# Query, key and value projections of six local-attention layers: one fp32 matmul, or three in float32r halves

**Profile.** The page is one execution under the profiler, slowest core; times in us unless marked ns, Lnnn a source line. Parts: engine busy times, 40 slices in busy tenths (PEclk is TensorE's granted clock), DMA queues, the critical chain, the costliest instruction groups (busy, mean ns, idle before and its releaser), DMA issues. The chain is left out here.

```text
span 3772.0 us, 71455 instructions
## 1 busy us (share of the span) xinstructions
PE 3516.9 (93%) x23687; PEld 2353.7 (62%) x23687; DVE 2421.7 (64%) x4609; ACT 2174.1 (58%) x5796; POOL 1562.7 (41%) x1286
## 2 busy tenths in 40 slices
PE   7969999999999999999999999999999979899998
PEld 4746666666666666666666666666666648666666
DVE  4557667656676666676666766666666535476776
ACT  2436556566565565565655655566656524377776
POOL 2436445444454454454544544455544415200010
PEclk9989999999999999999999999999999989799999
DMA  0010000000000000000000000000000010000000
GB/s 26 0 50 1 2 2 1 24 7 2 2 1 24 7 2 2 1 24 7 2 2 2 23 7 2 2 2 7 7 2 2 1 36 1 1 1 1 0 0 11
DMA packets 20691, 27.78 MB, mean 7 GB/s; under 512 B 4909, under 2 KB 16995, under 8 KB 19555
## 3 DMA queue, kind: packets, MB, share of 16 engines
q1 hardware_dynamic: 20323, 22.86, 2.0%
HBM read 21.81 MB, written 1.05 MB: 6 GB/s over the span
## 5 line engine op out<-in xcount | busy, mean ns | idle before, releaser
L1177 POOL TENSOR_TENSOR loc_qk<-loc_qk,loc_t 128x512 f32<-128x512 f32 x384 | 491.9, 1281 | 1052.1 <-DVE loc_ss L1002 1024.1
L632 PE MATMUL bank<-loc_wqkv,loc_xs 128*128 (+1 forms) x1152 | 635.5, 649 | 30.0 <-POOL loc_xs L1162 14.6
L892 ACT ACTIVATE loc_ex<-loc_sm,loc_mx 128x160 f32<-128x160 f32 (+1 forms) x1536 | 624.2, 413 | 0.9 <-DVE loc_mx L1055 0.8
L670 PE MATMUL bank<-loc_pT,loc_V 128*64 128x128 f32 x3072 | 580.9, 297 | 2.7 <-ACT loc_pTb L868 2.7
L998 DVE TENSOR_TENSOR loc_qk<-bank,loc_tab 128x512 f32<-128x512 f32 x384 | 259.1, 675 | 448.9 <-ACT loc_sq L843 441.9
L1184 POOL TENSOR_TENSOR loc_qk<-loc_qk,loc_rn 128x512 f32<-128x512 f32 x384 | 398.4, 1068 | 224.3 <-DVE loc_rn L151 224.3
L1202 POOL TENSOR_TENSOR loc_ex<-loc_ex,loc_rr 128x1024 f32<-128x1024 f32 (+1 forms) x192 | 425.6, 2217 | 116.4 <-DVE loc_rr L1032 92.7
L876 ACT ACTIVATE loc_OT<-bank 128x512 f32<-128x512 f32 x192 | 114.2, 595 | 548.7 <-PE bank L673 507.9
L670 PEld LDWEIGHTS bank<-loc_pT,loc_V 128*64 128x64 f32 x3072 | 289.0, 137 | 139.8 <-issue 75.6
L843 ACT ACTIVATE loc_sq<-bank 128x512 f32<-128x512 f32 x384 | 226.8, 597 | 235.4 <-PE bank L632 215.8
L673 PE MATMUL bank<-loc_pTb,loc_V 32*64 32x32 f32 x2304 | 343.8, 229 | 0.0
(11 more groups left out here) (238 smaller groups left out, 6382.6 us busy)
## 6 DMA issues: line engine op xcount, KB each, us to landing
loc_wqkv<-L_ffn_Wqkv SPq DMA_DIRECT2D x6, 1536.0 KB, 6.6
loc_wo<-L_ffn_Wo SPq DMA_DIRECT2D x6, 512.0 KB, 4.0
loc_w<-L_ffn_W SPq DMA_DIRECT2D x6, 341.0 KB
moe_w<-L_ffn_W SPq DMA_DIRECT2D x1, 1024.0 KB
out<-otok SPq DMA_DIRECT2D x4, 256.0 KB, 2.5
cst<-shape_tables SPq DMA_DIRECT2D x1, 827.0 KB, 4.6
loc_w<-L_ffn_W SPq DMA_DIRECT2D x6, 128.0 KB
C_wq<-L_xattn_W_q SPq DMA_DIRECT2D x1, 512.0 KB, 3.5
```

Of the source, the lines that this page charges most:

```text
L632: nc.tensor.matmul(bank[:, :], xs[:, j % 2, :], rhs, start=True, stop=True).then_inc(full, 1)
L670: last = nc.tensor.matmul(bank[lo:hi, i * P:(i + 1) * P], V[:, jk, h, :], pT[:, 2 * r + e, i, :], start=True, stop=(jk == 0))
L892: last = nc.scalar.activation(ex[:, jt % 2, i, 0:w], sm[:, i, 0:w], ACT.Exp, bias=mx[:, i:i + 1], accum_out=rs[:, i:i + 1])
L1177: chain.link(g.tensor_tensor(x, x, t2[:, s, :, :], ALU.add))
```

**Old kernel.**

| what | before |
|---|---|
| measured runs | 3788.05, 3795.83, 3776.86 us |
| profiled execution, span | 3772.0 us |
| mean granted TensorE clock | 0.956 |
| PE busy over the span | 93% |
| DVE, ACT, POOL busy over the span | 64%, 58%, 41% |
| PE busy in 1500 to 2000 us, inside the local layers | 479.89 of 500 us |
| POOL busy in the same stretch | 245.40 of 500 us |
| PE waits of over 1 us in all, 500 to 2500 us | 82.9 us together |

**Computes.**

```python
def attn_layer(x, Wqkv, qs, ksc, Wo):
    qkv = x @ Wqkv
    q, k, v = jnp.split(qkv, 3, -1)
    ...
    q = l2norm(q) * qs
    k = l2norm(k) * ksc
    ...
    out = local_attention(q, k, v)
    ...
    return out @ Wo
...
for i in range(DEPTH):
    x = attn_layer(shift_tokens(x), Wqkv[i], q_scale[i], k_scale[i], Wo[i]) + x
    x = ffn_layer(shift_tokens(x), ln_g[i], ln_b[i], W1[i], b1[i], W2[i], b2[i]) + x
```

**Patch.** The layer's projection weights are loaded to one buffer `wraw`, and GpSimd splits them in six chunks into a high half `wh` (rounded to float32r) and a low half `wl` (the rest). The shifted tokens are split in the same way, into `xh` and `xl`. Each projection becomes three accumulating matmuls, xh by wh, xh by wl and xl by wh. The halves have one buffer for all layers, so GpSimd's split of a layer waits, for the two value chunks, until the last value projections of the layer before are done. The scales share memory with `ex` now.

```diff
-        wqkv = b_("wqkv", [P, 2, 3 * H * DH])
+        wraw = b_("wraw", [P, 3 * H * DH])
+        wh, wl = b_("wh", [P, 3 * H * DH], F32R), b_("wl", [P, 3 * H * DH], F32R)
...
-        xs = b_("xs", [P, 2, P])
+        xh, xl = b_("xh", [P, 2, P], F32R), b_("xl", [P, 2, P], F32R)
+        xs = b_("xs", [P, P])
...
-                    sp.wait_ge(sq_in, l * (4 * NT * B) + 1)
-                    load_qkv(sp, l + 1, (l + 1) % 2)
+                    sp.wait_ge(wl_in, 6 * l + 6)
+                    load_qkv(sp, l + 1)
...
                     if s == 0:
-                        if j == 0:
-                            pe.wait_ge(wqkv_in, (u // B) * 16 + 16)
-                        pe.wait_ge(xs_in, 2 * n + 2)
...
+                        pe.wait_ge(xs_in, 4 * n + 4)
+                    if j == 0:
+                        pe.wait_ge(wl_in, (u // B) * 6 + s + 1)
                     bank, q, full, free = pj.next()
                     wait(pe, free, q)
...
-                    nc.tensor.matmul(bank[:, :], xs[:, j % 2, :], rhs, start=True, stop=True).then_inc(full, 1)
+                    for k_, (x, w) in enumerate(((xh, wh), (xh, wl), (xl, wh))):
+                        last = nc.tensor.matmul(bank[:, :], x[:, j % 2, :], w[:, chunk(s)], start=(k_ == 0), stop=(k_ == 2))
+                    last.then_inc(full, 1)
...
-            def shifted(dst, b, at, width, done, before):
+            def shifted(b, at, slot, before):
...
+                g.tensor_copy(xs[0:hc, :], src[0:hc, at + 1:at + 1 + P]).then_inc(xs_in, 1)
+                pool.wait_ge(xs_in, 4 * before + 1)
+                g.tensor_copy(xs[hc:P, :], src[hc:P, at:at + P]).then_inc(xs_in, 1)
+                pool.wait_ge(xs_in, 4 * before + 2)
+                g.tensor_tensor(xh[:, slot, :], xs[:, :], ones[:, 0:1].broadcast_to([P, P]), ALU.mult).then_inc(xs_in, 1)
+                pool.wait_ge(xs_in, 4 * before + 3)
+                g.tensor_tensor(xl[:, slot, :], xs[:, :], xh[:, slot, :].bitcast(F32), ALU.subtract).then_inc(xs_in, 1)
+
+            def split(l):
+
+                pool.wait_ge(wqkv_in, 16 * l + 16)
+                for s in range(6):
+                    if s >= 4:
+                        wait(pool, proj.full[s % 2], value_job(l, s))
+                    w = wraw[:, chunk(s)]
+                    if s in (0, 4, 5):
+                        g.tensor_tensor(wh[:, chunk(s)], w, ones[:, 0:1].broadcast_to([P, 512]), ALU.mult).then_inc(wh_in, 1)
+                    else:
+                        g.tensor_copy(wh[:, chunk(s)], w).then_inc(wh_in, 1)
+                    pool.wait_ge(wh_in, 6 * l + s + 1)
+                    g.tensor_tensor(wl[:, chunk(s)], w, wh[:, chunk(s)].bitcast(F32), ALU.subtract).then_inc(wl_in, 1)
...
             pool.wait_ge(f_done, 1)
-            shifted(xs[:, 0, :], 0, 0, P, xs_in, 0)
+            shifted(0, 0, 0, 0)
+            split(0)
             it = steps((chain,), step)
             it(0)
-            with pool.Fori(1, UNITS) as u:
+            with pool.Fori(1, B) as u:
                 it(u)
+            with pool.Fori(1, DEPTH) as l:
+                split(l)
+                with pool.Fori(0, B) as b:
+                    it(l * B + b)
```

More of the change, by code:

```diff
@@ L460, in local @@
         w2 = b_("w2", [P, 3, P])
-        scales = b_("scales", [P, DEPTH, 2, DH])
         tab = b_("tab", [P, DEPTH, 2, 2, NT, DH])
@@ L477, in local @@
         ex = b_("ex", [P, 2, H, P + W])
+        scales = ex[:, 0, :, :].rearrange("p h t -> p (h t)")[:, 0:DEPTH * 2 * DH]\
+            .rearrange("p (l a d) -> p l a d", l=DEPTH, a=2)
         mx = b_("mx", [P, H])
@@ L492, in local @@
         wqkv_in, wo_in, wf_in = s_("wqkv_in"), s_("wo_in"), s_("wf_in")
-        ready = s_("ready")
+        wh_in, wl_in = s_("wh_in"), s_("wl_in")
         xs_in, sq_in = s_("xs_in"), s_("sq_in")
@@ L532, in steps, with load_qkv, chunk @@
             return iteration
[L534 to L537, removed]
+        def load_qkv(sp, l):
+            sp.dma_start(wraw[:, :], ins["L0_ffn_Wqkv"][bass.ds(l, 1), :, :].rearrange("o p n -> p (o n)"))\
                 .then_inc(wqkv_in, 16)
+        def chunk(s):
+            at = (s % 2) * H * DH + (s // 2) * 512 if s < 4 else 2 * H * DH + (s - 4) * 512
+            return slice(at, at + 512)
         def load_wo(sp, l):
@@ L564, in _ @@
             sp.dma_start(b1[:, :, :, :], ins["L0_ffn_b1"]).then_inc(c_in, 16)
-            load_qkv(sp, 0, 0)
+            load_qkv(sp, 0)
             load_wo(sp, 0)
@@ L597, in next_layer @@
                 load_ffn(sp, l)
-            sp.wait_ge(wqkv_in, 16)
-            load_qkv(sp, 1, 1)
+            sp.wait_ge(wl_in, 6)
+            load_qkv(sp, 1)
             with sp.Fori(1, DEPTH - 1) as l:
@@ L622, in project @@
                     if s == 0:
-                        if j == 0:
-                            pe.wait_ge(wqkv_in, (u // B) * 16 + 16)
-                        pe.wait_ge(xs_in, 2 * n + 2)
-                    at = (s % 2) * H * DH + (s // 2) * 512 if s < 4 else 2 * H * DH + (s - 4) * 512
+                        pe.wait_ge(xs_in, 4 * n + 4)
+                    if j == 0:
+                        pe.wait_ge(wl_in, (u // B) * 6 + s + 1)
                     bank, q, full, free = pj.next()
                     wait(pe, free, q)
-                    half = (u // B) % 2
-                    rhs = wqkv[:, half, at:at + 512] if isinstance(half, int) else \
-                        wqkv[:, bass.ds(half, 1), at:at + 512].rearrange("p o n -> p (o n)")
-                    nc.tensor.matmul(bank[:, :], xs[:, j % 2, :], rhs, start=True, stop=True).then_inc(full, 1)
+                    for k_, (x, w) in enumerate(((xh, wh), (xh, wl), (xl, wh))):
+                        last = nc.tensor.matmul(bank[:, :], x[:, j % 2, :], w[:, chunk(s)], start=(k_ == 0), stop=(k_ == 2))
+                    last.then_inc(full, 1)
                 def turn_p(g):
@@ L1153, in _, with value_job @@
             g = nc.gpsimd
-            def shifted(dst, b, at, width, done, before):
+            def shifted(b, at, slot, before):
                 hc = P // 2
                 src = yT[:, bass.ds(b, 1), :].rearrange("p o t -> p (o t)") if not isinstance(b, int) else yT[:, b, :]
[L1160 to L1163, removed]
+                g.tensor_copy(xs[0:hc, :], src[0:hc, at + 1:at + 1 + P]).then_inc(xs_in, 1)
[17 more added lines that the diff above has]
+                    g.tensor_tensor(wl[:, chunk(s)], w, wh[:, chunk(s)].bitcast(F32), ALU.subtract).then_inc(wl_in, 1)
+            def value_job(l, s):
+                if isinstance(l, int) and l == 0:
+                    return 0
+                per = proj.steady // 2
+                return (l * B - 1) * per + (proj.first // 2 - per) + (12 if s == 4 else 13)
             def step(u, j):
@@ L1193, in next_input @@
                         pool.wait_ge(f_done, un + 1)
-                    shifted(xs[:, jn % 2, :], un % B, jn * P, P, xs_in, n + 1)
+                    shifted(un % B, jn * P, jn % 2, n + 1)
                 def probabilities(r):
```

**Forecast.** The prediction took TensorE to bound the local layers: 3788 us, less 109 saved on projections, plus 10 for the first layer's split and 6 for waits, gave about 3695 us, with a range of 3640 to 3755.

**Outcome.** New time over old: 0.9854, so faster.

The changed kernel took 3731.76 us (median of four runs, 3722.91 to 3735.8) against 3791.82 us for the kernel before beside it: a ratio of 0.9854, 95% interval 0.983 to 0.9878. That is 46 to 64 us less.

A forecast was written before the change was run, and what follows sets the result against it.

The forecast's parts named there:

- The saving per projection: Local layers' projections: TensorE held 0.77 us instead of 0.96, saving 0.19 us each, 109 us over 576 projections.
- The waits: TensorE in the local layers: as it shortens, waits on ScalarE and VectorE grow, taking back some 5 to 10 us.
- GpSimd's new work is mostly off the path: Token split, under 1.3 us a step, fits a 2.21 us wait; weight split, about 15 us a layer, a 22.38 us gap.
- The start: First layer's weight split on GpSimd: it alone has no idle gap to hide in, so 10 us are charged.
- The clock: Projections where the clock is lowered: both sides of the saving stretch there; left out, with no size given.

**Why the prediction was right in direction and range, and where its sum was off.**

The prediction was faster, 3695 us in a range of 3640 to 3755; the time was 3731.76 us. It expected 93 us and about 60 came, 51 between the two traces. Three terms missed in the same direction, by some 27, 10 and 7 us, and a range of 33 to 148 us saved was wide enough to hold them.

**The cause.** TensorE bounds the local layers, and a projection in three float32r matmuls holds it for 831 ns in place of 974 ns, at the full granted clock and in the mean of the six projections. With one fp32 matmul put back and everything else of the change kept, the kernel took 3790.84 us, 1.0002 times the time before (0.998 to 1.0024). So the measured gain is that of the matmul form, and of nothing else in the change. The barest pair shows why: the second of two projections in a row held TensorE for 858 ns in fp32 and holds it for 690 ns now, three times 230 ns. With the product of the two low halves added as a fourth matmul, the same position holds it for 920 ns, so the fp32 form costs nearly four products. "FP8 and Floating Point Precision" of the Trainium skill, under TensorE Precision Notes, says that true FP32 takes four passes (the four products of high and low halves); the trace agrees roughly, 858 being 3.7 times 230, and the change leaves out one of four, the product of the two low halves.

**The saving per projection was too large: the term that was mis-sized.** The prediction took 0.19 us, 0.96 in the local layers less 0.77 in the experts, and so 109 us. For the very position that gave the 0.96, the triple holds TensorE for 0.81 us: its second matmul starts 0.35 us after the first, where it was 0.31 in the experts and is 0.23 inside a run. And one of the six positions, the second half of q, saves only 75 ns (954 to 879): the fp32 form held TensorE there for as long as in the first half (962), the triple for 74 ns longer than there (805). From its third matmul to the narrower score matmul behind it pass 0.33 us, where 0.23 pass in the first half; why is not shown. In the mean the saving is 0.143 us, 82 us in all.

**The waits were too small: 6 us in the sum, some 16 us in the trace.** The prediction took waits on ScalarE and VectorE to give back 5 to 10 us. A unit has four steps of six projections, 0.86 us to save in each. Steps 1 and 3 pass it on (0.83 and 0.93 us), steps 0 and 2 only 0.52 and 0.49 us, so about 0.35 us a step comes back twice in 24 units. In step 2 PE meets VectorE's copies for the feed-forward mean, which did not become faster: that wait rose from 34.0 to 40.8 us, in the middle unit from 1.60 to 1.94. In step 0 it meets VectorE's work on the backward scores, which the token split made later (below). With one matmul a projection fewer the kernel took 3660.57 us, and only 71 of 132 us came through: the nearer PE comes to these chains, the less a saving on it is worth.

**"GpSimd's new work is mostly off the path" was right for the weights and too smooth for the tokens.** The split of a layer takes 12.8 us, runs in the gap at the end of a unit and leaves 6.5 to 8.0 us of it over, and with fp32 put back and all of GpSimd's work kept no cost could be measured (1.0002 times the time before). But the two small instructions of the token split were expected to vanish in GpSimd's own wait of 2.21 us. They push the joins (GpSimd's adds of the rotary products) into VectorE's norms, where a small instruction then takes 1.18 in place of 0.19 us. With the token split left out, step 0 took 26.42 us in place of 26.76, some 8 us over the units, and the 4.7 us that TensorE waited for the backward scores were gone; the timed runs (3726.58 against 3731.76 us) are too close to show it. "SBUF — State Buffer" of the Trainium skill, under Who interferes with whom, says that a VectorE instruction with two inputs in SBUF and a GpSimd instruction that reads SBUF share a port, and that one blocks until the other is done; the trace agrees, the long instruction ends within 0.1 us of the join.

**The start was about right.** 10 us were charged for the first layer's split; the first projection starts 3.8 us later, and the first unit takes 1.5 us longer where others save 2.8, together about 8 us.

**The clock was left out of the sum, and about 7 us lie there.** 82 less 16 and 8 leaves 58, and the two traces differ by 51. Over the 91 steps behind the first unit, what the steps took beyond their times at the full clock came to 52.5 us before and 59.8 after, which is those 7 us; the time at the lower level of the clock (a granted share of 0.5) within the local layers rose from 199 to 251 us. The clock also differs from one execution to the next: 13 timed runs of the kernel before had a mean granted clock of 0.947 to 0.958 and took 3801.7 to 3770.29 us, the longer the lower the clock. The profiled one had 0.956, near the quick end, and the changed kernel's 0.947; the timed runs, at 0.951 and 0.945 in the median, are some 60 us apart.

**What to carry to other kernels.**

On an engine that bounds a stage, measure how long a form of work holds it up to the start of the next work, and read that between neighbours of the kind it will get: a triple priced among its own kind came out 61 ns short here. Then ask, step by step, which other engine's chain lies just behind; here two of four steps passed the full saving on and two did not. Work moved to an idle engine is not free when it shares a path with a busy one: its own idle time was large enough, and it still lengthened VectorE's small instructions (by some 28 us over the local layers).

**What was not expected of the hardware.**

One more matmul a projection cost 171 us, where one fewer gave 71. Of the 171, 60 are waits of TensorE at the head of a unit, up to 4.8 us each, that no semaphore explains (66.0 us in all, 5.8 with three matmuls). The lists of DMA queues show what changed with it; first with three matmuls, then with four:

```profile
q8 instruction: 234, 3.83, 0.4%
```

```profile
q8 instruction: 256, 4.19, 0.4%
```

22 packets more were fetched, and TensorE's loop of 23 turns jumps back 22 times. In each of the 22 units behind a jump the fourth matmul of the first projection starts 0.9 to 4.8 us late, and each time it starts 1.2 to 1.5 us after a packet of this queue has landed. With three matmuls a packet lands at about the same place of most units without such a pause; but where it came late, in the first units of three layers, TensorE paused some 6 us into the unit (0.9 to 2.7 us) and went on 1.4 to 1.5 us after the landing. So the longer program seems to need that packet's instructions already at the head of the loop, before they are there. "Runtime: NRT & Kernel Launch" of the Trainium skill, under Instruction fetch mechanics, says that instructions come in blocks of 16 KiB and that a taken branch to a block that is not at hand stalls; 0.36 MB in 22 packets is 16 KB each, in agreement. The list does not tell which engine a packet is for, and no run took the fetch away, so this cause is argued from the rows and not shown. In 8 of the 22 units the pause has a second price: right behind it the clock is at its lower level, 1.2 GHz in place of 2.4, and the matmuls start 0.43 us apart in place of 0.23 (in one of them the granted share was 1.00 ahead of a pause of 1.80 us, and 0.50 in the 2.09 us behind it).
